# Cross-attention scores in a transformer decoder layer: three split products against two, with operands paired by DMA

### What is the reference?

```python
x = layernorm(x + self_attention(x))        # 16 heads, causal
x = layernorm(x + cross_attention(x, ctx))
x = layernorm(x + moe(x))                   # 8 experts, top 2

def cross_attention(query, kv, Wq, bq, Wkv, bkv, Wo, bo):
    q = query @ Wq + bq
    k, v = jnp.split(kv @ Wkv + bkv, 2, axis=-1)      # each into 16 heads of 16 channels
    rel = jnp.abs(jnp.arange(Nk)[None, :] - jnp.arange(Nq)[:, None] - (Nk - Nq))
    bias = -slopes[:, None, None] * rel
    scores = jnp.einsum('bhqd,bhkd->bhqk', q, k) / sqrt(16) + bias[None]
    attn = softmax(scores, axis=-1)
    return jnp.einsum('bhqk,bhkd->bhqd', attn, v) @ Wo + bo
```

### Which lines change?

The first cross scores take two products per head in place of three. Each strip holds two heads, whose channels now lie in alternate rows (the weights' columns are permuted before the launch). New tiles `k_pairs` hold, for each of the two heads, the high part of its keys in its own rows and the low part in the other head's rows; four DMAs per batch put them there from `k_parts`, which is now one buffer and not two. Two DMAs per batch copy the high queries into the other head's rows. So one product of 32 rows computes high times high and high times low together. The copies that spread the keys for the turned scores are two DMAs a batch in place of eight, as every second row is one access pattern. The bank assignment (`BANKS`) and the step lists of all engines are new; of the lists, that of the DMA queue is shown.

```diff
@@ -179,7 +179,8 @@
         k_strips = [sb(f"k_strips{p}", [P, HALF, 2, STRIP_KEYS]) for p in range(2)]
         k_x = sb("k_x", [P, HALF, EVEN_KEYS])
         q_parts = [split(f"q_parts{p}", [P, 2, HALF, T]) for p in range(2)]
-        k_parts = [split(f"k_parts{p}", [P, HALF, EVEN_KEYS]) for p in range(2)]
+        k_pairs = [sb(f"k_pairs{p}", [P, HALF, 2, EVEN_KEYS], F32R) for p in range(2)]
+        k_parts = split("k_parts", [P, HALF, EVEN_KEYS])
         v_x = [sb(f"v_x{p}", [P, NC, HEADS, 2 * D]) for p in range(2)]
 
         lowered_x = [sb(f"lowered_x{p}", [T, KEYS]) for p in range(3)]
...
@@ -228,6 +229,8 @@
         ctx_loaded = [sem(f"ctx{p}_loaded") for p in range(2)]
         stored = sem("out_stored")
         keys_spread = sem("keys_spread")
+        keys_paired = sem("keys_paired")
+        queries_paired = sem("queries_paired")
 
         names = [
 
...
@@ -345,10 +348,26 @@
                 sp.wait_ge(s["strips_filled"], min(b, 1) + 1)
                 since(sp, s["scoresT_x_mm"], (b - 1) * HEADS)
                 for head in range(2):
-                    for r in range(STRIPS):
-                        row = STRIP * r + D * head
-                        sp.dma_start(k_strips[b % 2][row:row + D, :, head, 0:KEYS], k_x[row:row + D, :, 0:KEYS])\
-                            .then_inc(keys_spread, 16)
+                    sp.dma_start(k_strips[b % 2][head::2, :, head, 0:KEYS], k_x[head::2, :, 0:KEYS])\
+                        .then_inc(keys_spread, 16)
+
+            def pair_keys(b):
+
+                sp.wait_ge(s["kx_parts"], (b + 1) * HALF)
+                since(sp, s["scores_x_mm"], (b - 1) * HEADS)
+                for head in range(2):
+                    for part in range(2):
+                        at = (head + part) % 2
+                        sp.dma_start(k_pairs[b % 2][at::2, :, head, :].bitcast(F32), k_parts[part][head::2, :, :].bitcast(F32))\
+                            .then_inc(keys_paired, 16)
+
+            def pair_queries(b):
+
+                sp.wait_ge(s["qx_parts"], b + 1)
+                for head in range(2):
+                    queries = q_parts[b % 2][0]
+                    sp.dma_start(queries[1 - head::2, head].bitcast(F32), queries[head::2, head].bitcast(F32))\
+                        .then_inc(queries_paired, 16)
 
             def stage_weights(k):
                 if k == 0:
...
@@ -371,11 +390,13 @@
                 sp.dma_start(out[b], y3[:]).then_inc(stored, 16)
 
             for step, *at in (
-                (load_columns,), (load_queries,), (load_keys,), (load_xT, 1), (load_causal,), (load_ctx, 0),
-                (load_kv,), (load_outs,), (load_x, 0), (load_rows,), (load_cross,), (load_x, 1), (load_ctx, 1),
-                (load_x, 2), (load_near,), (spread_keys, 0), (load_ctx, 2), (load_ctx, 3), (load_alibi,), (load_x, 3),
-                (spread_keys, 1), (stage_weights, 0), (spread_keys, 2), (stage_weights, 1), (stage_weights, 2),
-                (spread_keys, 3), (stage_weights, 3), (store, 0), (store, 1), (store, 2), (store, 3),
+                (load_columns,), (load_queries,), (load_keys,), (load_xT, 1), (load_causal,), (load_kv,),
+                (load_ctx, 0), (load_rows,), (load_ctx, 1), (load_outs,), (load_x, 0), (load_cross,), (load_x, 1),
+                (load_x, 2), (spread_keys, 0), (pair_keys, 0), (load_alibi,), (load_ctx, 2), (load_x, 3),
+                (pair_queries, 0), (load_near,), (spread_keys, 1), (load_ctx, 3), (pair_keys, 1), (pair_queries, 1),
+                (stage_weights, 0), (pair_keys, 2), (spread_keys, 2), (stage_weights, 1), (pair_queries, 2),
+                (stage_weights, 2), (pair_keys, 3), (pair_queries, 3), (spread_keys, 3), (stage_weights, 3),
+                (store, 0), (store, 1), (store, 2), (store, 3),
             ):
                 step(*at)
             sp.wait_ge(stored, nb * 16)
...
@@ -567,17 +588,16 @@
 
             def scores_cross(b, j):
                 if j == 0:
-                    pe.wait_ge(s["qx_parts"], b + 1)
-                if j % 2 == 0:
-                    pe.wait_ge(s["kx_parts"], b * HALF + j // 2 + 1)
+                    pe.wait_ge(queries_paired, (b + 1) * 2 * 16)
+                    pe.wait_ge(keys_paired, (b + 1) * 4 * 16)
                 n = (b * QUADS + j) * STRIPS
                 dst = [take(("sx", b, j, r), s["lowered_x_sb"], n + r + 1) for r in range(STRIPS)]
-                for a, c in ((1, 0), (0, 1), (0, 0)):
+                for a in (1, 0):
                     for r in range(STRIPS):
                         m, row, head = place(j, r)
                         mm = pe.matmul(dst[r][0:T, 0:EVEN_KEYS], q_parts[b % 2][a][row:row + STRIP, head, m, :],
-                                       k_parts[b % 2][c][row:row + STRIP, m, :], start=(a == 1), stop=(a + c == 0))
-                        if a + c == 0:
+                                       k_pairs[b % 2][row:row + STRIP, m, head, :], start=(a == 1), stop=(a == 0))
+                        if a == 0:
                             mm.then_inc(s["scores_x_mm"], 1)
 
             def lows_turned(b, m):
@@ -593,7 +613,7 @@
                 if b == 0 and j == 0:
                     pe.wait_ge(s["strip_ends"], 2)
                 if j == 0:
-                    pe.wait_ge(keys_spread, (b + 1) * 2 * STRIPS * 16)
+                    pe.wait_ge(keys_spread, (b + 1) * 2 * 16)
                 pe.wait_ge(s["q_strips_sb"], b * QUADS + j + 1)
                 n = (b * QUADS + j) * STRIPS
                 dst = [take(("st", b, j, r), s["probs_x_sb"], n + r + 1) for r in range(STRIPS)]
...
@@ -808,7 +827,7 @@
                         awaited(act, "columns")
                         act.wait_ge(s["filled"], 5)
                 since(act, s["kx_parts"], (b - 1) * HALF + g + 1)
-                since(act, keys_spread, b * 2 * STRIPS * 16)
+                since(act, keys_spread, b * 2 * 16)
                 act.wait_ge(s["kx_mm"], b * HALF + g + 1)
                 nc.scalar.activation(k_x[:, g, 0:KEYS], held["kx", b, g][:, 0:KEYS], ACT.Identity,
                                      bias=xbk_col[:, g:g + 1]).then_inc(s["kx_sb"], 1)
...
@@ -1020,7 +1039,7 @@
                 dve.wait_ge(s["scores_x_mm"], n + 1)
                 since(dve, s["lowered_x_sb"], n - 2)
                 since(dve, s["lows_mm"], (b - 1) * HALF + m + 1)
-                low = row + D * (1 - head)
+                low = row + 1 - head
                 nc.vector.tensor_tensor_reduce(
                     out=lowered_x[n % 3][:], in0=held["sx", b, j, r][0:T, 0:KEYS],
                     in1=alibi_sb[:, m, :], scale=-1.0, scalar=TOP, op0=ALU.add, op1=ALU.min,
...
@@ -1255,8 +1274,9 @@
 
             def keys_parts(b, g):
                 pool.wait_ge(s["kx_sb"], b * HALF + g + 1)
-                since(pool, s["scores_x_mm"], (b - 1) * HEADS)
-                parts([t[:, g, :] for t in k_parts[b % 2]], k_x[:, g, :]).then_inc(s["kx_parts"], 1)
+                since(pool, keys_paired, b * 4 * 16)
+                parts([t[:, g, :] for t in k_parts], k_x[:, g, :])\
+                    .then_inc(s["kx_parts"], 1)
 
             def near_cross(b, j):
                 quad = b * QUADS + j
...
@@ -1326,8 +1346,9 @@
 
     lows = np.zeros((P, HALF, P), np.float32)
     for m in range(HALF):
-        lows[:, m, 1::D] = steps[m]
-        lows[:, m, 2::D] = -steps[m] * np.arange(P, dtype=np.float32)[:, None]
+        for head in range(2):
+            lows[:, m, 2 + head::STRIP] = steps[m]
+            lows[:, m, 4 + head::STRIP] = -steps[m] * np.arange(P, dtype=np.float32)[:, None]
     return lows.reshape(P, -1)
 
 
@@ -1338,9 +1359,9 @@
     marks = np.zeros((P, 2, 3), np.float32)
     for r in range(STRIPS):
         for head in range(2):
-            row = STRIP * r + D * (1 - head)
-            marks[[row, row + 2], head, 0] = 1.0
-            marks[row + 1, head, 1] = 1.0
+            row = STRIP * r + 1 - head
+            marks[[row, row + 4], head, 0] = 1.0
+            marks[row + 2, head, 1] = 1.0
             marks[row, head, 2] = 1.0
     return marks.reshape(P, 6)
 
...
@@ -1366,9 +1388,10 @@
                           for h in heads], axis=1),
         "marks": mark_columns(),
         "channels": np.concatenate([np.arange(h * D, (h + 1) * D) for h in heads]),
-        "own_slopes": np.stack([np.where(np.arange(P) // D % 2 == h, 1.0 / slope(np.arange(P) // D), 0.0)
+        "rows": np.arange(C).reshape(HALF, STRIPS, 2, D).swapaxes(2, 3).reshape(-1),
+        "own_slopes": np.stack([np.where(row % 2 == h, 1.0 / slope(row // STRIP * 2 + row % 2), 0.0)
                                 for h in range(2) for _ in range(HALF)], axis=1).astype(np.float32),
-        "own": np.stack([(np.arange(P) // D % 2 == h) for h in range(2)], axis=1).astype(np.float32),
+        "own": np.stack([(row % 2 == h) for h in range(2)], axis=1).astype(np.float32),
     }
 
 
@@ -1381,6 +1404,10 @@
     shapes = shape_constants()
```

(165 more changed lines are left out.)

109 lines of the change are left out of this document (removed), and 70 rows, old and new, of the table BANKS.

### What did one profiled run look like?

The page is one execution under the profiler, slowest core; times in us unless marked ns, Lnnn a source line. Parts: engine busy times, 40 slices in busy tenths (PEclk is TensorE's granted clock), DMA queues, the critical chain, the costliest instruction groups (busy, mean ns, idle before and its releaser), DMA issues.

```text
span 142.1 us, 4825 instructions; the slowest of 8 cores (141.1 to 142.1 us)
## 1 busy us (share of the span) xinstructions
PE 130.8 (92%) x1750; PEld 101.4 (71%) x1750; DVE 101.9 (72%) x444; ACT 82.9 (58%) x218; POOL 85.5 (60%) x116
## 2 busy tenths in 40 slices
PE   6999999999999999899989989999999999999910
PEld 2698768789977687678767768876777777767800
DVE  1037973875679967967892597949966978898991
ACT  4036999999989474456649946685257553111100
POOL 8604199793994008979899996429984472061501
PEclk9999999999999999999999999999999999999997
DMA  3999942356430041023404036000000001010101
GB/s 99 212 305 309 282 146 79 72 144 178 94 74 13 5 114 40 5 44 69 148 2 150 15 63 164 28 0 5 2 5 0 5 0 35 5 32 0 35 0 32
DMA packets 5429, 10.69 MB, mean 75 GB/s; under 512 B 951, under 2 KB 3383, under 8 KB 5406
## 3 DMA queue, kind: packets, MB, share of 16 engines
q1 hardware_dynamic: 5262, 10.15, 25.6%
q10 hardware_dynamic: 144, 0.23, 0.7%
HBM read 8.38 MB, written 0.46 MB: 62 GB/s over the span
## 4 chain that ended last, share of the span: by engine, by line
PE 26%; POOL 10%; DVE 8%; issue 7%; ACT 2%; POOLq 0%; DVEq 0%; ACTq 0%
PE bank L419 9%; PE bank L603 5%; PE bank L620 4%; POOL probsT_x L1267 3%; PE bank L578 3%; POOL wexp_lo L1198 2%; PE bank L406 2%; PE bank L412 1%; DVE acc L1106 1%; POOL ctx_parts_lo L1247 1%; PE bank L400 1%; POOL k_parts_lo L1237 1%; DVE stats L993 1%; DVE lowered_x L1024 1%; POOL rstd L1204 1%
## 5 line engine op out<-in xcount | busy, mean ns | idle before, releaser
L1024 DVE CUSTOM_DVE_ANT_0 lowered_x<-bank,alibi_sb 112x375 f32<-112x375 f32 x64 | 31.5, 543 | 5.4 <-PE bank L578 5.1
L858 ACT ACTIVATE probsT_x<-bank 128x336 f32<-128x336 f32 x64 | 24.3, 456 | 9.3 <-PE bank L603 9.3
L1267 POOL TENSOR_TENSOR probsT_x<-probsT_x,near_sb 119x448 f32<-119x448 f32 x16 | 18.4, 1152 | 5.3 <-ACT probsT_x L858 5.3
L1204 POOL TENSOR_TENSOR rstd<-veps,minus_half 112x1 f32<-112x1 f32 x12 | 6.7, 561 | 21.0 <-DVE veps L997 21.0
L967 DVE CUSTOM_DVE_ANT_0 probs_s<-bank,square_sb 112x112 f32<-112x112 f32 x64 | 13.2, 269 | 5.1 <-PE bank L487 3.4
L603 PE MATMUL bank<-q_strips,k_strips 32*128 32x112 f32 x384 | 15.0, 284 | 0.6 <-DVE q_strips L1034 0.2
L603 PEld LDWEIGHTS bank<-q_strips,k_strips 32*128 32x128 f32 x384 | 12.4, 186 | 4.2 <-issue 2.9
L419 PE MATMUL bank<-wexp_hi,x2T_lo 128*112 128x512 f32 (+1 forms) x34 | 14.0, 411 | 0.0
L1229 POOL TENSOR_TENSOR probs_s<-probs_s,nmax_s 112x448 f32<-112x448 f32 x8 | 7.4, 936 | 10.6 <-DVE nmax_s L967 10.6
L419 PE MATMUL bank<-wexp_lo,x2T_hi 128*112 128x512 f32 (+1 forms) x34 | 12.9, 380 | 0.0
L620 PE MATMUL bank<-probsT_x,v_x 128*32 128x112 f32 (+1 forms) x384 | 12.4, 262 | 0.6 <-issue 0.4
(11 more groups left out here) (142 smaller groups left out, 342.8 us busy)
## 6 DMA issues: line engine op xcount, KB each, us to landing
w_stage<-in_w_staged_dram SPq DMA_DIRECT2D x4, 512.0 KB, 3.8
ctxT<-in_ctx_turned_dram SPq DMA_DIRECT2D x4, 376.0 KB, 6.5
k_strips<-k_x SPq DMA_DIRECT2D x32, 46.9 KB, 2.1
near_sb<-in_near_dram SPq DMA_DIRECT2D x1, 833.0 KB
xwkv<-in_w_kv_dram SPq DMA_DIRECT2D x1, 512.0 KB, 9.2
rows_sb<-in_rows_dram SPq DMA_DIRECT2D x1, 512.0 KB, 9.4
w_cross_sb<-in_w_cross_dram SPq DMA_DIRECT2D x1, 512.0 KB, 10.8
x_in<-in_x_dram SPq DMA_DIRECT2D x4, 112.0 KB, 10.0
```

Of the source, the lines that this page charges most:

```text
L858: nc.scalar.activation(probsT_x[quad % 3][:, :, r * T:(r + 1) * T], held["st", b, j, r][:, 0:NC * T].rearrange("p (c t) -> p c t", t=T), A ...
L1024: nc.vector.tensor_tensor_reduce(out=lowered_x[n % 3][:], in0=held["sx", b, j, r][0:T, 0:KEYS], in1=alibi_sb[:, m, :], scale=-1.0, scalar= ...
L1267: nc.gpsimd.tensor_tensor(probs, probs, near_sb[:, STRIPS * j:STRIPS * (j + 1), :] .rearrange("p h t -> p (h t)"), ALU.mult).then_inc(s["n ...
```

### What were the times without the change?

| | before |
|---|---|
| time, median of 3 runs | 144.15 us |
| time of the profiled execution | 144.11 us |
| span of the profiled core (slowest of 8) | 142.1 us |
| spans of the 8 cores | 141.1 to 142.1 us |
| granted TensorE clock, mean per core | 0.987 to 0.993 |
| TensorE busy | 130.8 us (92%) |
| VectorE busy | 101.9 us (72%) |
| GpSimd busy | 85.5 us (60%) |
| ScalarE busy | 82.9 us (58%) |
| DMA moved | 10.69 MB |

### Faster or slower?

| | before | after |
|---|---|---|
| time, median | 144.19 us (144.05 to 144.29, 4 runs) | 146.13 us (145.95 to 146.31, 4 runs) |
| time of the profiled execution | 144.11 us | 145.95 us |
| span of the slowest core | 142.1 us | 143.9 us |
| median span of the other seven | 141.7 us | 139.2 us |

A forecast was written before the change was run, and what follows sets the result against it. TensorE was taken to bound the kernel; 2.6 us saved less 0.5 and 0.3 gave 1.8 us, about 142.3 us, and 142.0 us was predicted, a little lower for the new order of TensorE's shortened queue, range 139.8 to 144.4.

The forecast's parts named there:

- What bounds the kernel: Where the change acts, TensorE bounds, 8 or 9 tenths busy in slices 2 to 38; GpSimd nearest second in slices 16 to 24.
- The removed products: First cross scores: 64 of 192 matmuls removed from 16 quads, 0.16 us per round of four strips, about 2.6 us saved.
- the hop of the query parts through a DMA: First batch, path query, parts, scores: the new hop was expected to show 0.5 us, other self-attention work being ordered into it.
- the places where GpSimd would set the pace: Where GpSimd's multiplications set the pace, the saving shrinks, as GpSimd gives nothing back: 0.3 us taken off.
- the forecast 2 to 4: Between the parts and the scores: the new copies, 188 KB for keys and less for queries, were put at 2 to 4 us.
- the sum: Whole kernel: 2.6 - 0.5 - 0.3 = 1.8 us saved, hence about 142.3 us.
- the reordering could add or cost a microsecond either way: The new order of the work: allowed a microsecond of gain or loss, with no term in the 1.8 us.
- The way named for the slower side: Hop after the query parts shows in every batch, about 1 us each, 4 us against 2.6 saved: 145.5 us; slower had chance 0.18.

### Why was the prediction wrong?

Forecast were 142.0 us, with a range of 139.8 to 144.4, and faster; measured were 146.13 us against 144.19, slower.

**The main cause is the new place of one load in the DMA queue, not the products or their copies.** The change also reorders the queue, and the 833 KB load of `near_sb` went from the start of the kernel (issued at about 9 us) to about 37 us, right ahead of the copy that spreads the second batch's keys (the second key spread). On one traced core the spread then took 7.3 us to land. ScalarE, which overwrites the spread's source next, waited 3.0 us; TensorE, whose next cross scores need the bank that ScalarE empties by this write, stood idle for 2.1 us; and its granted clock, 1.00 until then, fell to 0.50 until 58 us. That core took 143.9 us, the other seven 139.2 us in the median. Low clocks and long spans struck 11 of 32 core executions, at least one in every launch, and a launch lasts as long as its slowest core. With that one load moved back, the spread landed in 2.3 to 2.5 us on all eight cores of a launch, 34 core executions took 139.0 to 140.8 us, and that launch 142.74 us against 144.13 to 144.34 us for the kernel before. The new bank assignment has a share in it, as it ties these scores to ScalarE's write; what the late load would cost with the old one was not measured.

The Trainium skill, page DMA: Bandwidth & Descriptors, section Queues, rings and completion order, says that on each DMA engine the descriptors of a ring are consumed in order. All these transfers come from one issuing engine, and the traces fit this: the second spread took 4.3 to 7.3 us behind the near load (eight cores), and 2.3 to 2.5 us with that load early.

**What bounds the kernel** (TensorE, busy in nearly every slice): right. It is also why the hole hurt: there is no slack behind it.

**The removed products, 0.16 us for each round of four, 2.6 us in all.** The term was right on the engine and mis-sized at the end: with the near load early and a third product put back, the line's busy time rose by 2.76 us, but the core's span by only 1.4 us.

**The charges of 0.5 us for the hop of the query parts through a DMA and of 0.3 us for the places where GpSimd would set the pace.** The hop hardly showed: on none of the eight cores, of the changed kernel or of the one with the near load early, is a wait of TensorE for a pairing copy of queries or keys listed (one of 0.3 us is, on a core of the kernel in which products were added). The copies of key parts landed in a median of 2.3 us, within the forecast 2 to 4. GpSimd's 0.3 us was not tested by itself. With the near load early and the third product put back, which leaves the copies, the new layout and the new order, a core took 141.0 us on both chips, and a core of the kernel before 141.4 us on one and 141.85 on the other. So the rest of the change gives 0.4 to 0.85 us net, where the sum charged 0.8. The two errors nearly cancel, which is luck: with the near load early a core took 139.6 us, 1.8 to 2.2 us less than in the kernel before, where the sum had 1.8.

**The step that failed** is "the reordering could add or cost a microsecond either way", which put nothing into the sum. The added copies were priced, and the order that they share with the loads was not read. The diff shows the near load moved from ahead of the first key spread to right ahead of the second, and that move cost the launch 3.4 us (146.13 against 142.74 us, in different series of runs, in which the kernel before took 144.19 and 144.13 to 144.34). The way named for the slower side, the query hop showing in every batch for 145.5 us, gave nearly the measured time by a mechanism that no run shows.

**The clock** had no term at all. An idle stretch of 2.1 us cost another 1.9 us through it: from the first product behind the stretch to the end of the span the core took 92.7 us, and a core that had not waited 90.8 us. In a kernel with twelve products added at this place, a core on which ScalarE waited 3.0 us for the spread as well kept its clock at 1.00, needed 90.8 us for the same rest and took 142.2 us, not 143.9, though the work was more. The Trainium skill, page TensorE: Matmul & The Clock Gate, section What's actually happening, has the idle level at 1.2 GHz; the trace agrees, with 0.50 of 2.4 GHz.

### What carries over to other kernels?

When a change to one stage comes with a new order of the DMA queue, read the order as a change of its own: a large load right ahead of a small copy whose source is about to be overwritten can make that copy late, and every engine behind the buffer with it. Look also at which matmul banks the waiting engine holds, since they carry the wait on to TensorE. On several cores the question is not how late in the median but on the worst of eight, so look at spans and granted clock of every core before the page of the slowest. And where TensorE has no slack, price an idle gap at its length plus the time at half clock behind it (here 2.1 and 1.9 us); a gap that can't be removed may be worth filling.

### What did the runs show of the hardware that was not expected?

- The same 833 KB load, issued at the same point of the program on all cores (36.9 us on core 1, 37.5 on core 0), left the next copy 5.1 us to land on core 1 and 7.3 us on core 0. Core 0 moved 37 GB/s from 38 to 40 us, core 1 moved 142 and the six others 65 to 122. Why some cores are slower, and not always the same ones, stays open.
- The clock fell to 0.50 (52 to 55.5 us) also behind two gaps of only 0.72 and 0.35 us, on one traced core, in the kernel with the near load early; it took 140.6 us against a median of 139.6. Another core with 0.7 and 0.4 us at the same places kept the full clock. A second core had the same mean clock of 0.977 without a trace.
- A further round of four products, one on each strip of 32 rows, at 376 columns, added 0.17 us of busy time for all four, while one product took 0.33 us from start to end.
